# First attention: four chunks of queries and keys projected ahead of it in place of six, and eight units of projection inside it

**Profiler page.** How to read it: one execution, slowest core, us unless ns; L and a number is a source line. 1 busy time by engine, 2 the same in 40 slices (tenths; PEclk the granted TensorE clock), 3 DMA queues, 4 the chain that set the end, 5 groups by cost and what they waited for, 6 DMA issues and landing times.

```text
span 360.6 us, 7954 instructions; the slowest of 8 cores (357.3 to 360.6 us)
## 1 busy us (share of the span) xinstructions
PE 313.1 (87%) x2520; PEld 217.2 (60%) x2523; DVE 215.5 (60%) x453; ACT 153.0 (42%) x291; POOL 82.5 (23%) x110
## 2 busy tenths in 40 slices
PE   4868988899999989999887999999999999897262
PEld 4423444776697878877544766866866766544031
DVE  0167876665766764266285886466577272585845
ACT  1334342433243334413311234566567777535630
POOL 2044900312233233980000000100110000006800
PEclk9999999999999999999998899999999999999867
DMA  6849395654567746506132120220430000000000
GB/s 134 269 126 224 54 237 113 130 120 107 124 149 172 162 106 173 181 2 142 48 70 55 39 35 25 55 69 0 93 82 7 2 1 3 0 2 0 0 1 31
DMA packets 21719, 30.14 MB, mean 84 GB/s; under 512 B 6576, under 2 KB 14512, under 8 KB 21680
## 3 DMA queue, kind: packets, MB, share of 16 engines
q1 hardware_dynamic: 21680, 29.63, 35.3%
HBM read 10.39 MB, written 0.26 MB: 30 GB/s over the span
## 4 chain that ended last, share of the span: by engine, by line
PE 65%; DVE 8%; issue 6%; DMA 6%; ACT 5%; DVEq 4%; POOLq 3%; POOL 1%; SPq 1%; ACTq 0%
PE ps_o L1127 8%; PE ps L1102 8%; PE ps_o L811 5%; DMA qk<-qk 4%; PE ps L951 4%; PE ps_s L1058 3%; PE ps_s L782 3%; POOLq L1895 2%; PE ps_s L784 2%; PE ps L979 2%; PE ps L870 2%; PE ps L749 2%; PE ps_o L843 2%; PE ps_s L1050 2%; PE ps_s L843 2%
## 5 line engine op out<-in xcount | busy, mean ns | idle before, releaser
L1366 ACT ACTIVATE probs<-ps 128x520 f32<-128x520 f32 (+1 forms) x80 | 50.8, 648 | 48.8 <-PE ps L1102 37.3
L1272 ACT ACTIVATE p_wide<-ps_s 128x512 f32<-128x512 f32 (+1 forms) x48 | 25.3, 527 | 48.6 <-PE ps_s L787 47.8
L1844 POOL TENSOR_TENSOR pl_wide<-p_wide 128x512 f16<-128x512 f32 (+1 forms) x32 | 25.9, 827 | 74.5 <-ACT p_wide L1272 74.5
L1432 DVE TENSOR_REDUCE mx<-ps 128x1 f32<-128x512 f32 (+1 forms) x64 | 28.1, 483 | 12.0 <-PE ps L752 11.9
L1638 DVE TENSOR_REDUCE mx_half<-ps_s 128x1 f32<-128x512 f32 x43 | 28.4, 685 | 8.2 <-PE ps_s L1058 7.8
L811 PE MATMUL ps_o<-v,p_wide 128*128 128x64 bf16 (+1 forms) x480 | 29.7, 193 | 0.3 <-POOL pl_wide L1844 0.3
L1102 PE MATMUL ps<-qpad_c,keys_c 128*128 128x260 f32 x128 | 29.2, 315 | 1.0 <-ACT qpad_c L1338 0.9
L811 PEld LDWEIGHTS ps_o<-v,p_wide 128*128 128x128 bf16 x480 | 26.8, 98 | 3.8 <-issue 2.7
L811 PE MATMUL ps_o<-v,pl_wide 128*128 128x65 bf16 x320 | 28.1, 193 | 0.0
L1102 PEld LDWEIGHTS ps<-qpad_c,keys_c 128*128 128x128 f32 x128 | 21.5, 191 | 9.5 <-issue 7.5
L1127 PE MATMUL ps_o<-probs,vc 128*32 128x260 f32 x256 | 24.1, 393 | 1.0 <-ACT sums L1318 1.0
(11 more groups left out here) (277 smaller groups left out, 666.1 us busy)
## 6 DMA issues: line engine op xcount, KB each, us to landing
qk<-qk SPq DMA_DIRECT2D x48, 256.0 KB, 3.6
keys_c<-st_ck SPq DMA_DIRECT2D x8, 256.0 KB, 3.8
wv<-in_L_attn_Wv SPq DMA_DIRECT2D x2, 512.0 KB, 8.9
w1n<-in_L_ffn_w SPq DMA_DIRECT2D x1, 1024.0 KB, 11.3
w2n<-in_L_ffn_w SPq DMA_DIRECT2D x1, 1024.0 KB, 5.7
wq<-in_L_attn_Wq SPq DMA_DIRECT2D x1, 1024.0 KB, 4.6
wk<-in_L_attn_Wk SPq DMA_DIRECT2D x1, 1024.0 KB, 6.6
wo<-in_L_attn_Wo SPq DMA_DIRECT2D x1, 1024.0 KB, 7.4
```

Source lines behind the costliest of these rows:

```text
L1272: eng.activation(p_wide[:, t % WIDE_RING, 0:w], ps_s[:, t % 2, 0:w], ACT.Exp, scale=SCALE1)\
L1366: eng.activation(probs[:, s.t % PRING, :, 0:w], score_bank(s)[:, :, 0:w], ACT.Exp, scale=SCALE2)\
L1432: op = eng.tensor_reduce(mx[:, s, qt:qt + 1], ps[:, bank, c:c + P * (qt + 1)], AX.X, ALU.max)
L1844: eng.tensor_tensor(pl_wide[:, s, 0:w], p_wide[:, s, 0:w], upper(p_wide[:, s, 0:w]), ALU.subtract)\
```

**Timings so far.**

| what | before |
|---|---|
| three runs, us | 374.24, 361.43, 364.24 (median 364.24) |
| profiled execution: time, span of the slowest core | 362.15 us, 360.6 us |
| busy: PE, DVE, ACT, POOL | 87%, 60%, 42%, 23% of the span |
| granted TensorE clock, core 2 | 0.971 of full speed over the span, 1.00 in every stretch shown up to 190 us |
| the chain that ended last, by engine | PE 65%, DVE 8%, issue 6%, DMA 6%, ACT 5% |
| SyncE issues the first eight loads of qk1 (line 626) | from 43.60 us, for 7.46 us |
| PE's first score of the first attention (line 782) | 60.42 us, after 1.01 us of waiting for the DMA `qk<-nm` |
| PE idle before line 767 until `DVE qk L1549` | 0.9 us in 4 times |

**Computes.**

```python
q = (x @ Wq).reshape(N, S, 16, 64).transpose(0, 2, 1, 3)   # k and v alike
logits = einsum('nhid,nhjd->nhij', q, k) / 8 + causal      # 512 x 512 for a head
out = einsum('nhij,nhjd->nhid', softmax(logits), v)
x = layernorm(x + out.transpose(0, 2, 1, 3).reshape(N, S, 1024) @ Wo + bo)
...  # a cross attention with a context of 1024, then a quantised feed-forward block
```

**Modification.**

`EARLY` falls from 6 chunks to 4, so 8 units are projected ahead and 8 inside. The table `LATE_AT` places the eight: heads 2, 3, 4 and 5 at part 1 as before, and head 4 at part 0, and heads 6, 7 and 8 at part 0. Each late unit waits until VectorE has read the late unit before it, and so do the row maxima and early transposes that share the bank. The row scores of heads 0 and 1 stand again between the last three of the units ahead, and the four transposes of w1 move from before units 16 to 19 to before units 13 to 16. At part 0, VectorE does the row maxima before it reads the late unit. `N1` is `10 + 2 * EARLY`, so it falls from 22 to 18. The size of one arena placeholder stays as it was.

```diff
--- before.py
+++ after.py
@@ -50,7 +50,8 @@
 WIDE_U, WIDE_R, WIDE_LAG, WIDE_RING = len(WIDE_UNITS), len(WIDE_ROW_UNITS), 2, 4
 WIDE_BY_VECTOR = (0,)
 WIDE_MAX_ROW = 96
-EARLY = 6
+EARLY = 4
+LATE_AT = {(2, 1): 0, (3, 1): 1, (4, 0): 2, (4, 1): 3, (5, 1): 4, (6, 0): 5, (7, 0): 6, (8, 0): 7}
 
 
 TILE_STEP = P + 4
@@ -370,7 +371,7 @@
 
 
         arena = ExitStack()
-        first_chunks = sb("first_chunks", [P, EARLY, 4, S], F32, arena)
+        first_chunks = sb("first_chunks", [P, 6, 4, S], F32, arena)
         w2n = sb("w2n", [P, 2, HID], F32, arena)
         w1n = sb("w1n", [P, HC, D], F32, arena)
         del first_chunks
@@ -753,6 +754,9 @@
                                     start=False, stop=True, skip_group_check=True)
                 mm.then_inc(row_ready, 1)
 
+            def late_before(n, u):
+                return sum(1 for at in LATE_AT if at < (n, u))
+
             def turn_max(n):
                 eng.wait_ge(maxed, n + 1)
                 if n:
@@ -760,9 +764,9 @@
 
                 if n < 4:
                     eng.wait_ge(i_kept, (4, 4, 6, 8)[n])
-                elif n - 4 < 2 * (8 - EARLY):
-                    eng.wait_ge(p1_dve, 8 + 2 * EARLY + n - 3)
-                elif sum(1 for head, _ in WIDE_TURNS if head + 1 < n):
+                else:
+                    eng.wait_ge(p1_dve, 8 + 2 * EARLY + late_before(n - 2, 2))
+                if sum(1 for head, _ in WIDE_TURNS if head + 1 < n):
                     eng.wait_ge(y1t_kept, sum(1 for head, _ in WIDE_TURNS if head + 1 < n))
                 eng.transpose(ps[0:2 * TT, 3, 0:P], nmx[:, n % GRP, :, :].bitcast(F32).rearrange("p r t -> p (r t)"),
                               ident[:, :]).then_inc(max_turned, 1)
@@ -877,8 +881,8 @@
                         row_unit(n - N1 + 3, r)
                 if n == N1 - 1:
                     turn_max(0)
-                if 16 <= n < 20:
-                    turn_ffn(n - 16)
+                if 13 <= n < 17:
+                    turn_ffn(n - 13)
                 free(own1, n, p1_act, p1_dve)
                 project(n, bank1(n))
             turn_max(1)
@@ -891,14 +895,16 @@
                 k = 2 * n + u - 1
                 if u and k < 4:
                     turn_ffn(4 + k)
-                elif u == 1 and 2 <= n < 2 + 2 * (8 - EARLY):
+                elif (n, u) in LATE_AT:
                     eng.wait_ge(max_kept, n + 2)
-                    project(N1 + n - 2, ps[:, 3, :])
+                    eng.wait_ge(p1_dve, 8 + 2 * EARLY + LATE_AT[n, u])
+                    project(N1 + LATE_AT[n, u], ps[:, 3, :])
                 elif (n, u) in WIDE_TURNS:
 
                     c = WIDE_TURNS[n, u]
                     eng.wait_ge(stored, 4 * (c // 2) + 4)
                     eng.wait_ge(max_kept, min(n + 2, H))
+                    eng.wait_ge(p1_dve, 8 + 2 * EARLY + late_before(n, u))
                     turn(ps[:, 3, :], lambda t: y1[:, t, c * P:(c + 1) * P]).then_inc(y_turned, 1)
 
             def score_unit(t):
@@ -1258,8 +1264,8 @@
                 eng.activation(qk[:, c, KH if which else QH, :], bank, ACT.Copy).then_inc(qk_hi, 1)
 
             for n in range(2 * EARLY):
-                if 6 <= n < 10:
-                    keep_ffn(n - 6)
+                if 3 <= n < 7:
+                    keep_ffn(n - 3)
                 qk_high(n, bank1(n + 10))
 
 
@@ -1274,8 +1280,8 @@
                 n, u = divmod(t, WIDE_U)
                 if u and 2 * n + u - 1 < 4:
                     keep_ffn(4 + 2 * n + u - 1)
-                elif u == 1 and 2 <= n < 2 + 2 * (8 - EARLY):
-                    qk_high(2 * EARLY + n - 2, ps[:, 3, :])
+                elif (n, u) in LATE_AT:
+                    qk_high(2 * EARLY + LATE_AT[n, u], ps[:, 3, :])
                 elif (n, u) in WIDE_TURNS:
                     c = WIDE_TURNS[n, u]
                     eng.wait_ge(y_turned, c + 1)
@@ -1464,10 +1470,10 @@
                 n, u = divmod(t, WIDE_U)
                 if u in WIDE_BY_VECTOR:
                     split(n, u)
-                if u == 1 and 2 <= n < 2 + 2 * (8 - EARLY):
-                    qk_low(2 * EARLY + n - 2, ps[:, 3, :])
                 if u == 0 and n + 2 < H:
                     row_max(n + 2, 1)
+                if (n, u) in LATE_AT:
+                    qk_low(2 * EARLY + LATE_AT[n, u], ps[:, 3, :])
                 if u == 2 and n + 3 < H:
                     row_max(n + 3, 0)
                 if u == 2 and n + 2 < H:
```

**Effect.** The kernel now needs 6.1% more time.

| what | before | changed |
|---|---|---|
| all times of the comparison, us | 374.24, 361.43, 364.24, 394.0, 374.17, 364.08 | 385.08, 384.31, 399.64, 385.67, 385.72, 386.32 |
| median, us | 369.21 | 385.7 |
| ratio of undisturbed executions | | 1.0613, 95% interval 1.0576 to 1.0649 |

The change made the kernel slower by 6%. The profiled execution of the changed kernel took 384.31 us, and its slowest core, core 3, 382.7 us. An execution is put aside as disturbed when the cores of one die (cores 0 to 3, or 4 to 7) are longer at a lower granted clock than those of the other, and the three at 385.67, 385.72 and 386.32 us stayed in because there all eight cores had the same low mean clock, 0.884 to 0.896.

What follows compares the result with a forecast made beforehand. TensorE was taken to bound the loop over heads. From 362.8 us, -0.5 ahead of the first score, +7.2 for four units, +1.2 for bank 3 waits and -1.0 for ring loads sum to +6.9: 369.7 us, range 364.5 to 373 us.

Steps and rivals of the forecast that it cites:

- the idle stretch: Ahead of the first score: TensorE, with fewer units, idle between about 43 and 53 us, first score near 60.4 us.
- The stretch ahead: Before the first score: four units, 7.2 us, leave TensorE, almost none comes back; 0.5 us of gain allowed.
- The loop pays for the four units in full: Loop over heads: TensorE bounds it, so four more late units cost 4 x 1.79 = 7.2 us.
- The waits for bank 3: Heads 4, 6 and 7: bank 3 users wait for a unit's copy and subtraction, perhaps 0.4 us each, 1.2 together.
- The wait for the loads of the ring: Loop over heads: longer heads leave loads more time, taking 1.0 us off the 2.0 us waited.
- The rival named in the prediction: First score some 6 us sooner, longer heads hide all load waits, about 363 us; no separate chance given.

Runs made afterwards that it cites:

- the later one: Profile of the changed kernel, unedited, measured a third time, beside itself with the idle stretch filled; 382.5 to 386.0, and 401.9, 403.1 us, median 384.64 us.

**Why the prediction was wrong.**

The forecast was 369.7 us, in a range of 364.5 to 373 us; the measurement was 385.7 us, beside 361.4 to 364.2 us for the three lowest of six executions of the kernel before.

**The main cause of the measured outcome is the granted clock of TensorE, on top of a loop that grew by some 8 us.** In the three executions behind the 385.7 us, all eight cores ran at a mean clock of 0.884 to 0.896. In the profiled one only cores 2 and 3 did; they held 0.81 from about 58 to 218 us and took 382.5 and 382.7 us, while core 0 ran the same program at 1.00 in almost all of that stretch and took 369.2 us: 13.3 us for the clock. From the first score to the first output projection alone core 2 took 104.8 us and core 0 96.6 us. Measured again on another chip, where every core had 0.956 to 0.97, the changed kernel took 371.7 us against 363.4 us for the one before, ratio 1.0235 (1.0206 to 1.0264). So 8.3 us belong to the program, and about 14 us to the clock. The Trainium skill, "TensorE: Matmul & The Clock Gate", Part 1, section "Seeing it yourself", describes a peak-current limiter that takes the whole die to 13/16 of the clock (81.2 %) under dense matmuls of several of its cores; the level agrees with the 0.81 measured. That it takes the whole die does not: in the profiled execution cores 2 and 3 had it and cores 0 and 1 did not, and the measurement decides.

**The step that failed: the idle stretch was forecast and priced at nothing.** The prediction said that TensorE, with four units fewer, would stand idle between about 43 and 53 us and that the first score would not come sooner for it. The idle stretch came, earlier and shorter (6.46 us on core 2, from 40.1 to 46.6 us, ahead of the row scores of head 0), and the first score stayed where it was (59.9 us in the mean of eight cores, before and after). The prediction took idle time to be free. It is not: the clock fell to 0.50 of full speed, and the first unit after it took 3.73 us in place of 1.9 us. That alone is small, since the load of head 1 holds the same point: with the stretch filled by seven matmuls whose results nobody uses, the first score came at 60.1 and 59.2 us in two profiles, against 59.7 to 60.5 us in three with the stretch left empty, and executions with no lowered core (none with a mean clock under 0.93) took 370.3 to 372.4 us on one chip, against 371.3 to 372.4 us on another with the stretch left empty. What is large is what came with it. On one chip the changed kernel had lowered cores in 8 of 8 executions and took 384.64 us in the median; with the stretch filled it had them in 2 of 7 and took 371.42 us; the kernel before had them in 4 of 11. The trace of the kernel before had no such idle stretch in this place, but it showed that the clock falls where TensorE waits: on core 2, behind a stretch in which TensorE was busy for 0.57 us of 2, it stood at 0.50 from about 193 to 196 us (stretch, its length, PE's busy us; the granted clock is third from the end).

```profile
190.00:192.00 2.00, 0.57 (x5) 0.51 (x5) 1.45 (x5) 0.71 (x3) 0.19 (x1) 1.00 0.16 35
192.00:194.00 2.00, 1.96 (x7) 1.72 (x8) 0.00 (x0) 0.60 (x1) 0.19 (x1) 0.69 0.22 46
194.00:196.00 2.00, 2.00 (x6) 1.55 (x6) 0.30 (x1) 0.00 (x0) 0.17 (x1) 0.50 0.22 42
```

The prediction had no term for the clock, neither for 0.50 nor for 0.81.

How the idle stretch does this is not shown. It is not necessary, since the kernel before and the changed kernel with the stretch filled had lowered cores too. It is not sufficient, since an idle stretch of 7.13 us put into the kernel before gave 370.6 us with no core's mean under 0.956, and on another chip the changed kernel had no lowered core. And in both profiles that show the long stretch at 0.81 the clock had first come back to 1.00: the stretch began at about 58 us in one and behind the attention, at about 189 us, in the other.

**The stretch ahead gives nothing back: right.** Four units fewer ahead brought no gain, because the row scores wait for their loads. The forecast allowed a gain of 0.5 us; measured was none, 59.9 us before and after in the mean of eight cores. The profiles on other chips, 59.7 and 60.5 us, lie within the 3 us by which cores of one execution differ.

**The loop pays for the four units in full: right, with a sum that was 1 us too small.** Core 0 took from its first score to the first output projection 147.68 - 59.49 = 88.2 us before and 157.22 - 60.66 = 96.6 us after, 8.4 us more; the forecast for this was 7.2 + 1.2 - 1.0 = 7.4 us. Four units at 1.79 us are 7.2 us. The waits for bank 3 were put at 1.2 us, all of them for a late unit to be read; those measured 0.6 + 0.3 = 0.9 us, and late units that waited for the turned maxima to be read, which the prediction did not name, added 0.6 us, so 1.5 us together. The wait for the loads of the ring was to fall by 1.0 us and fell from 1.6 to 0.7 us. The rest, 8.4 - 7.2 - 1.5 + 0.9 = 0.6 us, is not placed.

**The rival named in the prediction fell.** It had the first score some 6 us sooner, and about 363 us. Neither with the idle stretch nor with it filled did the first score come so much as 1 us sooner.

**The range was too narrow for what it left out.** For the program with no lowered core the forecast growth was 6.9 us and the measured one 8.3 us, and the 371.7 us lie in the range. The range held no case for the clock, although the three times known before the forecast spread from 361.43 to 374.24 us.

**What to carry to other kernels.**

When work is taken off TensorE ahead of a point that a load holds, no time is saved: the engine stands idle there instead. Keep such units where the engine would wait anyway, since there they cost nothing, and inside a loop that is bound by TensorE each costs its full length (four units, 8.4 us with their waits). Before a change leaves TensorE idle for several us on all cores, price it by the granted clock as well as by the idle time, and compare cores of one execution with each other: two cores with one program and different clocks separate the clock from the work at once. A slowdown with a lower mean clock on all cores should be measured on a second chip before it is put down to the code; here 14 of 22 us went away. And a mean clock such as 0.81 over 10 us is no proof of the 0.81 level: look at it in steps of 1 or 2 us, since it may be 0.50 and 1.00 in turn.

**What the runs showed of the hardware that was not expected.**

- A stretch at a granted clock of 0.81 can hold on two cores and not on the other two of their die: cores 2 and 3 in the first profile (0.894, 0.890; cores 0 and 1 at 0.966 and 0.970), cores 0 and 1 in the later one (0.898, 0.890; cores 2 and 3 at 0.962 and 0.967). In both profiles the cores concerned held it for some 160 us, from about 58 to 218 us and from about 189 to 351 us, and came back to 1.00 while the program went on.
- In every execution of the record with lowered cores, both cores of a pair (0 and 1, 2 and 3, 4 and 5, 6 and 7) were lowered or neither.
- It depends on the chip or the moment: none of 15 executions of three kernels on one chip had a core under 0.93, and 14 of 26 had on another.
- Idle time cost more than a like time spent on matmuls that nobody needs: with TensorE idle for 7.1 us the kernel took 370.6 us, with 6.0 us of such matmuls at the same place 367.7 us. That is 2.9 us more for 1.1 us more of delay; behind the idle time two units took 3.75 and 3.00 us in place of 1.94 us each.
